# Constants made between the first stages, adjacency copied by the scalar engine, branch moved behind layer 1

## The chip, the cores and the metric

The kernel runs on one core of one Trainium2 chip. The metric is the device time of one execution in microseconds (us). A core has five engines, each with its own queue of instructions that it works through in order: TensorE (PE in the rows; its weight loads are PEld), VectorE (DVE), ScalarE (ACT), GpSimd (POOL) and SyncE (SP), which here only starts transfers. They wait for one another on semaphores. TensorE has its own granted clock, full or half.

## The reference

`x` has 32 graphs of 512 nodes with 128 features, and `adj` is one 512x512 matrix of zeros and ones that all graphs share. Four layers follow one another, each as `x = layernorm(x + layer(x))`:

```
layer 0: Q = x@q; K = x@k; A = exp(tanh(Q K^T / sqrt(128) / 8) * 8) * adj; out = (A / rowsum(A)) @ x @ v
layer 1: xh = elu(x@Wi+bi); e = sigmoid(tgt_i + src_j + be) * (adj + 0.005*(adj == 0))
         out = [elu([e@xh, xh*rowsum(e)]@Wn + bn), xh] @ Wm + bm
layer 2: Chebyshev terms of L = I - D^-1/2 adj D^-1/2: relu(sum_k T_k(L) x W_k + bias)
layer 3: five gated steps on m = adj@h: z, r, candidate h
```

## The kernel before, in words

Four graphs are in flight at once, in slots 0 to 3, and eight rounds of four graphs cover the 32. A graph goes through some sixty stages (`x0`, `query`, `scores01`, `scores23`, `mix` ... for layer 0, `x1`, `xh`, `gates`, `edges`, `agg`, `sums1`, `self`, `out1` for layer 1, `x2`, `cheb01` ... `lap2` for layer 2, `x3` and `m0` to `t4` for layer 3). A table `SCHEDULE` gives each stage a due time and each engine a lag. `body(engine)` sorts the stages of the four slots by these times into one order for that engine, and `run` issues them in that order; everything is unrolled. On TensorE the order is turned so that a round begins with `cheb01` of slot 0 of the round before it. So what TensorE issues for round 0 alone ends with `x2` of slots 0 and 1.

A float32 matrix product is made of parts: a tile is split into a rounded `hi` and the rest `lo`, and three products are added (`three_pass`, L895 to L897). The constants are split in the same way before round 0. This set-up comes first on every engine:

- SP (L350 to L359) loads `adj`, `q`, `k`, the inputs of the four slots `xin`, the gate weights `w3`, `w4`, `w5`, `u3`, `u5` and the Chebyshev weights. ScalarE's queue issues 17 smaller loads (L456 to L468), and ScalarE then waits until its 15 loads counted by `s_small` have landed and VectorE's set-up is done.
- TensorE transposes `q`, `k` and the adjacency (L890), multiplies q and k (L909), transposes the gate weights (L912, L915) and sums the flag (L918). It then waits for `s_setup` and `s_flag`, loads the flag into a register, and branches: one body for an adjacency whose rounded rest `adjT_lo` is zero everywhere (`exact`), another one that also multiplies by `adjT_lo`.
- VectorE does the rest (L631 to L685) one after the other: the row sums `degree`; four copies of the transposed adjacency out of PSUM (L636); `adjT_hi` and `adjT_lo` (L638, L639); the flag (L641, L642); the sum of the weights' halves (L645); the gate weights, Chebyshev weights, `Wi`, `Wn`, `v`, the biases, and last the product `qk_hi`, `qk_lo` (L682 to L684). Only then `s_setup` becomes 1.
- GpSimd makes `dinv`, and after the flag the matrix `edge_mask` (L389, L391).

Round 0 begins when VectorE has finished: every engine has a `wait_ge(s_setup, 1)` in front of its first stage.

```
            pe.wait_ge(s_small, 16 * 15)
            pe.wait_ge(s_setup, 1)
            pe.wait_ge(s_flag, 1)
            inexact = pe.value_load(flag[0:1, 0:1])
```

Stages that the change touches on VectorE: `scores` multiplies exp'd scores by `adjT` (L718), `sums0` ends layer 0's mean (L729, L734), `x1` and `x2` make `xT_lo` (L688), `spread` takes mean and variance (L698, L705), `edges` applies `edge_mask` (L762), `sums1` multiplies the row sums by `H` (L767).

Of the kernel before, what the change touches and what calls it, by code (L numbers as in the profile page):

```python
# [23 lines left out]
F32 = mybir.dt.float32  # L24
# [5 lines left out]
P = 128  # L30
SLOTS = 4
# [113 lines left out]
def run(engine, stages, r, first=False, last=False):  # L145

    for name, s, behind in body(engine):
        if name in stages and not (first and behind) and not (last and not behind):
            stages[name](s, r - behind)
# [20 lines left out]
TURNS, XTS, GTS, NHS, COPIES, PRODUCTS, VECTORS, POOLS = map(len, (TURNED, XT, GT, NH, COPIED, PRODUCT, VECTOR, POOL))  # L170
DS = 129
# [4 lines left out]
def build(nc, x, adj, q, k, v, Wi, bi, We, be, Wn, bn, Wm, bm, cheb_w, cheb_b,  # L176
# [7 lines left out]
    with ExitStack() as ctx:  # L184
# [37 lines left out]
        flag_cols, flag = sb("flag_cols", [P, 1]), sb("flag", [1, 1], mybir.dt.int32)  # L222
# [64 lines left out]
        s_mask = sem("s_mask")  # L287
# [58 lines left out]
        def _(sp):  # L346
# [6 lines left out]
            for s in range(SLOTS):  # L353
                sp.dma_start(xin[s][:, :, :], xg[s]).then_inc(loaded[s], 16)
# [3 lines left out]
            sp.dma_start(u_in[:, 1, :], u5_w).then_inc(s_gru, 16)  # L358
            sp.dma_start(c_in[:, :, :], cheb_w.rearrange("k a c d -> c (k a) d")).then_inc(s_cheb, 16)  # L359
# [13 lines left out]
        def _(pool):  # L373
# [19 lines left out]
            pool.wait_ge(s_setup, 1)  # L393
# [60 lines left out]
        def _(act):  # L454
            for g, b in enumerate((w3_b, w4_b, w5_b, u3_b, u5_b)):
                act.dma_start(gate_bias[:, g:g + 1], col(b)).then_inc(s_small, 16)  # L456
# [7 lines left out]
            act.dma_start(v_sb[:, :], v).then_inc(s_small, 16)  # L464
# [37 lines left out]
            def stage_scores01(s, r):  # L502
                scores(s, r, (0, 1))
# [44 lines left out]
            def stage_cheb01(s, r):  # L548
                cheb(s, r, (0, 1))
# [67 lines left out]
        def _(dve):  # L617
# [34 lines left out]
            link(nc.vector.tensor_tensor(five[:, G_ZR, :], five[:, 3, :], five[:, G_R, :], ALU.subtract))
            split_const(Gw_hi[:, :, :], Gw_lo[:, :, :], five[:, 0:3, :])
            split_const(U3_hi[:, :], U3_lo[:, :], five[:, 4, :])
            dve.wait_ge(s_cheb, 16 * 3)
            nc.vector.tensor_tensor(c_sum[:, 0, :], c_in[:, 0, :], c_in[:, 1, :], ALU.add)
            nc.vector.scalar_tensor_tensor(out=c_sum[:, 1, :], in0=c_in[:, 2, :], scalar=4.0, in1=c_in[:, 1, :],
                                           op0=ALU.mult, op1=ALU.add)
            link(nc.vector.tensor_scalar(c_sum[:, 2, :], c_in[:, 2, :], 2.0, None, ALU.mult))
            link(nc.vector.tensor_tensor(c_sum[:, 0, :], c_sum[:, 0, :], c_in[:, 2, :], ALU.add))  # L660
            split_const(C_hi[:, :, :], C_lo[:, :, :], c_sum)
            split_const(Wi_hi[:, :], Wi_lo[:, :], Wi_in)
# [490 lines left out]
```

## Time and profile before

| | |
|---|---|
| runs | 1994.95, 1992.78, 1995.90 us, median 1994.95 |
| profiled execution | 1990.77 us |
| its span from first to last instruction | 1988.7 us |
| busy in the span | PE 1842.6 (93%), PEld 1433.9 (72%), DVE 1467.0 (74%), ACT 1353.1 (68%), POOL 917.8 (46%) |

The time of the profiled execution lies 2.07 us above its span. Busy time of TensorE counts a matmul from its start to a modelled end, so neighbours overlap. An idle stretch of an engine is put down to the instruction whose end released it. All times in the rows are in us from the start of the span.

### The profile page before, as it was taken

The numbers are of one execution on the slowest core, as the hardware profiler recorded it, in microseconds if no ns is written. First come the engines' busy times: TensorE is split into PE (matmuls) and PEld (weight loads), VectorE is DVE, ScalarE is ACT, GpSimd is POOL, SyncE is SP. The second block draws the span as 40 slices with busy tenths as digits, with TensorE's granted clock in tenths as the row PEclk, the third lists the DMA queues.
The fourth block names the chain that finished last, engine by engine and source line by source line (L and its number), as shares of the span: only waits on it lengthen the run. The fifth ranks groups of instructions, "written<-read, shape, count | busy, mean of one in ns | idle before, by whom it ended". The sixth has DMA issues, their size and how long they took to land.

```text
span 1988.7 us, 26575 instructions
## 1 busy us (share of the span) xinstructions
PE 1842.6 (93%) x9419; PEld 1433.9 (72%) x9419; DVE 1467.0 (74%) x3054; ACT 1353.1 (68%) x2689; POOL 917.8 (46%) x1009
## 2 busy tenths in 40 slices
PE   2999998999988999889998999989999899999997
PEld 2767776777767778577785877858778677776775
DVE  6787677866887667876688667886677876778666
ACT  0766678576775767667685667866668666685666
POOL 2354444444454453644436344363444544435444
PEclk6999999999999999999999999999999999999999
DMA  2000001000010000100000000100001000000000
GB/s 70 22 1 1 1 1 43 1 1 1 1 43 1 1 1 6 38 1 1 1 17 27 1 1 0 44 1 1 1 1 44 1 1 1 1 22 1 1 1 22
DMA packets 13480, 20.94 MB, mean 11 GB/s; under 512 B 2721, under 2 KB 5025, under 8 KB 13217
## 3 DMA queue, kind: packets, MB, share of 16 engines
q1 hardware_dynamic: 10768, 18.68, 2.8%
q8 instruction: 76, 1.25, 0.3%
q10 hardware_dynamic: 2576, 0.53, 0.1%
q14 instruction: 60, 0.48, 0.1%
HBM read 10.82 MB, written 8.39 MB: 10 GB/s over the span
## 4 chain that ended last, share of the span: by engine, by line
PE 71%; DVE 14%; ACT 6%; POOL 6%; issue 2%; DMA 0%; DVEq 0%; SPq 0%; ACTq 0%; POOLq 0%
PE psA L1068 7%; PE psA L1069 7%; PE psA L1098 7%; PE psB L895 5%; PE psB L896 5%; PE psB L897 5%; PE psA L890 5%; PE psA L895 4%; PE psA L896 3%; PE psA L897 3%; PE psB L966 3%; PE psA L966 3%; DVE E L762 2%; ACT X L480 2%; DVE stat L698 2%
## 5 line engine op out<-in xcount | busy, mean ns | idle before, releaser
L439 POOL TENSOR_TENSOR S<-S,H 128x512 f32<-128x512 f32 x160 | 221.5, 1384 | 450.3 <-ACT S L582 450.3
L1068 PE MATMUL psA<-adjT_hi,nh_hi 128*128 128x512 f32 x640 | 266.3, 416 | 10.0 <-ACT H L568 10.0
L480 ACT ACTIVATE X<-X,shift,rstd 128x128 f32<-128x128 f32 x512 | 210.4, 501 | 90.0 <-POOL shift L410 89.0
L1069 PE MATMUL psA<-adjT_hi,nh_lo 128*128 128x512 f32 x640 | 253.1, 395 | 0.0
L434 POOL TENSOR_TENSOR xT_lo<-H,xT_hi 128x512 fp32r<-128x512 f32 x160 | 217.8, 1374 | 72.5 <-ACT xT_hi L590 40.4
L850 DVE SCALAR_TENSOR_TENSOR E<-E 128x512 f32<-128x512 f32 x160 | 177.1, 1107 | 61.4 <-ACT E L586 59.8
L845 DVE SCALAR_TENSOR_TENSOR E<-E,H 128x512 f32<-128x512 f32 x160 | 126.4, 790 | 115.8 <-ACT E L576 115.4
L405 POOL TENSOR_TENSOR neg_mean<-zero_cols,mv 128x4 f32<-128x4 f32 x128 | 28.7, 224 | 346.3 <-DVE mv L705 345.4
L688 DVE TENSOR_TENSOR gT_lo<-psA,gT_hi 128x512 fp32r<-128x512 f32 x160 | 108.9, 689 | 94.1 <-ACT gT_hi L572 94.1
L1098 PE MATMUL psA<-E,u5T 128*128 128x512 f32 x320 | 164.4, 595 | 3.2 <-DVE E L845 3.2
L580 ACT ACTIVATE E<-psB,z_bias 128x512 f32<-128x512 f32 x160 | 110.3, 689 | 78.4 <-PE psB L1092 77.3
L1068 PEld LDWEIGHTS psA<-adjT_hi,nh_hi 128*128 128x128 f32 x640 | 120.4, 188 | 44.9 <-DVE nh_lo L688 15.3
L576 ACT ACTIVATE E<-psB,r_bias 128x512 f32<-128x512 f32 x160 | 110.1, 688 | 59.7 <-PE psB L897 59.0
L854 DVE SCALAR_TENSOR_TENSOR H<-E,S 128x512 f32<-128x512 f32 x160 | 141.9, 887 | 5.5
L572 ACT CAST gT_hi<-psA 128x512 fp32r<-128x512 f32 x160 | 92.5, 590 | 76.5 <-PE psA L1069 76.4
L408 POOL TENSOR_TENSOR rstd<-rstd,neg_half 128x4 f32<-128x4 f32 x128 | 136.7, 1068 | 10.0
L1069 PEld LDWEIGHTS psA<-adjT_hi,nh_lo 128*128 128x128 f32 x640 | 120.5, 188 | 28.3 <-issue 3.8
L762 DVE SCALAR_TENSOR_TENSOR E<-E,edge_mask 128x512 f32<-128x512 f32 x128 | 124.7, 1033 | 0.1
L586 ACT ACTIVATE E<-psA,hv_bias 128x512 f32<-128x512 f32 x160 | 109.5, 684 | 13.8 <-PE psA L1098 11.7
L993 PE MATMUL psA<-E,U 128*128 128x512 f32 x256 | 116.8, 599 | 0.0
L698 DVE BATCH_NORM_STATS2 stat<-X 128x6 f32<-128x128 f32 x512 | 110.8, 279 | 1.4
L525 ACT ACTIVATE E<-psB,src_bias 128x512 f32<-128x512 f32 x128 | 77.5, 688 | 49.5 <-DVE src_bias L755 26.5
(226 smaller groups left out, 5317.2 us busy)
## 6 DMA issues: line engine op xcount, KB each, us to landing
xin<-in_x SPq DMA_DIRECT2D x32, 256.0 KB, 3.1
out<-X SPq DMA_DIRECT2D x32, 256.0 KB, 2.0
E<-in_adj SPq DMA_DIRECT2D x1, 1024.0 KB, 5.8
E<-in_L_gnn_w_w SPq DMA_DIRECT2D x3, 128.0 KB, 6.6
E<-in_L_gnn_weight SPq DMA_DIRECT2D x1, 192.0 KB, 5.4
E<-in_L_gnn_u_w SPq DMA_DIRECT2D x2, 64.0 KB, 6.0
Wm_sb<-in_L_gnn_Wm ACTq DMA_DIRECT2D x1, 128.0 KB, 6.0
E<-in_L_gnn_q SPq DMA_DIRECT2D x1, 64.0 KB, 5.6
```

The source lines that it names most:

```text
L434: nc.gpsimd.tensor_tensor(xT_lo[s][:, :], H[s][:, :], xT_hi[s][:, :].bitcast(F32), ALU.subtract).then_inc(pool_done[s], 1)
L439: nc.gpsimd.tensor_tensor(kept[s], kept[s], H[s][:, :], ALU.mult).then_inc(pool_done[s], 1)
L480: last = nc.scalar.activation(X[s][:, t, :], X[s][:, t, :], ACT.Identity, scale=rstd[s][:, t:t + 1], bias=shift[s][:, t:t + 1])
L698: last = nc.vector.bn_stats(out=stat[s][:, t, :], in_=X[s][:, t, :])
L762: nc.vector.scalar_tensor_tensor(out=E[s][:, t, :], in0=E[s][:, t, :], scalar=1.0, in1=edge_mask[:, t, :], op0=ALU.add, op1=ALU.mult).then ...
L850: nc.vector.scalar_tensor_tensor(out=h_new[s], in0=z_gate[s], scalar=1.0, in1=h_new[s], op0=ALU.add, op1=ALU.mult).then_inc(vector_done[s], 1)
L895: nc.tensor.matmul(dst, w_hi, m_hi, start=start, stop=False)
L896: nc.tensor.matmul(dst, w_hi, m_lo, start=False, stop=False)
L897: return nc.tensor.matmul(dst, w_lo, m_hi, start=False, stop=stop)
L1068: nc.tensor.matmul(psA[s][:, :], hi, adjT_hi[:, m, :], start=(m == 0), stop=False)
L1069: last = nc.tensor.matmul(psA[s][:, :], lo, adjT_hi[:, m, :], start=False, stop=(exact and m == TILES - 1))
L1098: nc.tensor.matmul(psA[s][:, :], U5[:, :], rh[s], start=False, stop=True).then_inc(product[s], 1)
```

## The change

VectorE's long set-up is cut into eight parts, counted by `s_setup` under the names of `SETUP`. Only `qk` (now read straight from PSUM) and `v` stay ahead of round 0. The others stand inside VectorE's stages of slots 0 and 1 in round 0: `Wi` and `Wn` ahead of `scores01` of slot 0, `Gw` ahead of `scores01` of slot 1, `C` ahead of `scores23` of slot 0, the mask ahead of `x1` of slot 0 (moved from GpSimd to VectorE), `adjT_hi`, `adjT_lo` and the flag ahead of `sums1` of slot 0, and the biases ahead of `x2` of slot 0. The flag is taken from a maximum and a minimum of `adjT_lo`. Each stage of another engine that reads a constant first waits for its part, in round 0 only. ScalarE copies the adjacency and the gate weights out of PSUM. SP loads `xin` of slots 1 to 3 behind the gate weights, and ScalarE's queue loads `v` first. TensorE's branch stands behind `x2` of slot 1, and the stages ahead of it are issued once for both bodies.

```diff
+SETUP = {name: n + 1 for n, name in enumerate(["qk", "Wi", "Wn", "Gw", "C", "mask", "adj", "bias"])}
 # SP
-            for s in range(SLOTS):
-                sp.dma_start(xin[s][:, :, :], xg[s]).then_inc(loaded[s], 16)
+            sp.dma_start(xin[0][:, :, :], xg[0]).then_inc(loaded[0], 16)
...
+            for s in range(1, SLOTS):
+                sp.dma_start(xin[s][:, :, :], xg[s]).then_inc(loaded[s], 16)
 # GpSimd
-            pool.wait_ge(s_flag_cols, 1)
-            nc.gpsimd.tensor_scalar(edge_mask[:, :, :], adjT[:, :, :], 0.0, ALPHA, ALU.is_equal, ALU.mult).then_inc(s_mask, 1)
-            pool.wait_ge(s_mask, 1)
-            nc.gpsimd.tensor_tensor(edge_mask[:, :, :], adjT[:, :, :], edge_mask[:, :, :], ALU.add).then_inc(s_mask, 1)
 # ScalarE
+            for t in range(TILES):
+                act.wait_ge(s_setup_turned, 2 + t)
+                nc.scalar.copy(adjT[:, t, :], psB[t][:, :]).then_inc(s_adjT, 1)
+            act.wait_ge(s_setup_turned, 2 + TILES)
+            nc.scalar.copy(five[:, 3, :], psA[1][:, 0:D]).then_inc(s_gates, 1)
...
             def stage_scores01(s, r):
+                if r == 0 and s == 2:
+                    act.wait_ge(s_setup, SETUP["C"])
 # VectorE
-            for t in range(TILES):
-                dve.wait_ge(s_setup_turned, 2 + t)
-                last = nc.vector.tensor_copy(adjT[:, t, :], psB[t][:, :])
+            dve.wait_ge(s_setup_qk, 1)
+            link(nc.vector.tensor_copy(qk_hi[:, :], psA[3][:, 0:D]))
+            nc.vector.tensor_tensor(qk_lo[:, :], psA[3][:, 0:D], qk_hi[:, :].bitcast(F32), ALU.subtract)
             dve.wait_ge(s_gru, 16 * 5)
             nc.vector.tensor_tensor(w_sum, w_in[:, :, 0, :], w_in[:, :, 1, :], ALU.add).then_inc(s_sum, 1)
+            dve.wait_ge(s_small, 16 * 15)
+            link(nc.vector.tensor_copy(v_hi[:, :], v_sb[:, :]))
+            nc.vector.tensor_tensor(v_lo[:, :], v_sb[:, :], v_hi[:, :].bitcast(F32), ALU.subtract).then_inc(s_setup, 1)
+            def setup_mask():
+                dve.wait_ge(s_adjT, TILES)
+                link(nc.vector.tensor_scalar(edge_mask[:, :, :], adjT[:, :, :], 0.0, ALPHA, ALU.is_equal, ALU.mult))
+                nc.vector.tensor_tensor(edge_mask[:, :, :], adjT[:, :, :], edge_mask[:, :, :], ALU.add).then_inc(s_setup, 1)
+            def setup_adj():
+                link(nc.vector.tensor_copy(adjT_hi[:, :, :], adjT[:, :, :]))
+                nc.vector.tensor_tensor(adjT_lo[:, :, :], adjT[:, :, :], adjT_hi[:, :, :].bitcast(F32),
+                                        ALU.subtract).then_inc(s_setup, 1)
+                dve.wait_ge(s_setup, SETUP["adj"])
+                nc.vector.tensor_reduce(flag_ends[:, 0:1], adjT_lo[:, :, :].bitcast(F32), AX.XY, ALU.max)
+                link(nc.vector.tensor_reduce(flag_ends[:, 1:2], adjT_lo[:, :, :].bitcast(F32), AX.XY, ALU.min))
+                link(nc.vector.tensor_scalar(flag_ends[:, :], flag_ends[:, :], 0.0, None, ALU.not_equal))
+                nc.vector.tensor_reduce(flag_cols[:, :], flag_ends[:, :], AX.X, ALU.max).then_inc(s_flag_cols, 1)
             def stage_x1(s, r):
+                if r == 0 and s == 0:
+                    setup_mask()
                 turn(s, r, "x1")
             def stage_sums1(s, r):
+                if r == 0 and s == 0:
+                    setup_adj()
             def stage_x2(s, r):
+                if r == 0 and s == 0:
+                    setup_bias()
                 turn(s, r, "x2")
+                if r == 0 and s == 0:
+                    dve.wait_ge(s_flag_sum, 1)
+                    nc.vector.tensor_copy(flag[:, :], psB[s][0:1, 0:1]).then_inc(s_flag, 1)
 # TensorE
-            pe.wait_ge(s_setup, 1)
-            pe.wait_ge(s_flag, 1)
-            inexact = pe.value_load(flag[0:1, 0:1])
+            pe.wait_ge(s_const, 4 + SLOTS)
+            pe.wait_ge(s_adjT, TILES)
+            pe.wait_ge(s_gates, 5)
+            pe.wait_ge(s_setup, SETUP["qk"])
...
+            run("tensor", all_stages(True), 0, first=True, part=0)
+            pe.wait_ge(s_flag, 1)
+            inexact = pe.value_load(flag[0:1, 0:1])
             with pe.If(inexact == 0):
```

`setup_Wi` (2 instructions), `setup_Wn` (5), `setup_Gw` (5), `setup_C` (6) and `setup_bias` (6) hold the instructions that stood in the old set-up for these constants, in the same shapes.

## Rows read from the trace of the kernel before

**Rows 1.** Page, part 4: the chain that ended last, by engine.

```profile
PE 71%; DVE 14%; ACT 6%; POOL 6%; issue 2%; DMA 0%; DVEq 0%; SPq 0%; ACTq 0%; POOLq 0%
```

**Rows 2.** Windows by engine: window, length, busy us (instructions), PE clock, DMA share, GB/s.

```profile
0.00:38.35 38.35, 5.49 (x27) 4.89 (x27) 28.18 (x46) 0.00 (x0) 14.03 (x17) 0.69 0.31 91
...
80.00:100.00 20.00, 15.22 (x59) 8.77 (x58) 16.70 (x34) 13.36 (x29) 11.88 (x13) 0.91 0.05 15
100.00:120.00 20.00, 19.37 (x70) 10.71 (x69) 18.81 (x29) 9.12 (x18) 14.80 (x8) 1.00 0.00 1
...
180.00:200.00 20.00, 20.00 (x89) 14.97 (x88) 14.16 (x18) 14.83 (x27) 10.46 (x8) 1.00 0.00 0
```

**Rows 3.** Timeline of the set-up: start, us, engine, line, operation, count, idle before.

```profile
2.60 2.79 SPq L354 DMA_DIRECT2D xin<-in_x  x4
...
11.11 0.47 ACTq L468 DMA_DIRECT2D Wn<-in_L_gnn_Wn  x1
...
12.49 1.23 DVE L638 CAST adjT_hi<-adjT 128x2048 fp32r<-128x2048 f32 x1
13.75 2.29 DVE L639 TENSOR_TENSOR adjT_lo<-adjT,adjT_hi 128x2048 fp32r<-128x2048 f32 x1
...
17.34 2.29 DVE L642 TENSOR_REDUCE flag_cols<-edge_mask 128x1 f32<-128x2048 f32 x1
19.66 0.56 DVE L645 TENSOR_TENSOR E<-E 128x384 f32<-128x384 f32 x1
...
20.27 0.90 PE L912 MATMUL psA<-ident,E 128*128 128x128 f32 x3 [8.33 <-DVE E L645]
...
27.26 4.49 POOL L391 TENSOR_TENSOR edge_mask<-adjT,edge_mask 128x2048 f32<-128x2048 f32 x1
27.42 4.75 DVE L628 TENSOR_TENSOR Gw_lo<-E,Gw_hi 128x384 fp32r<-128x384 f32 x1
...
33.92 0.56 DVE L628 TENSOR_TENSOR C_lo<-E,C_hi 128x384 fp32r<-128x384 f32 x1
...
37.15 0.29 DVE L684 TENSOR_TENSOR qk_lo<-E,qk_hi 128x128 fp32r<-128x128 f32 x1
...
38.39 1.94 PE L890 MATMUL psA<-ident,xin 128*128 128x128 f32 x8 [16.66 <-DVE qk_lo L684]
39.58 1.28 ACT L474 ACT_TABLE_LOAD   x1 [39.58 <-PE psA L890]
```

**Rows 4.** The load of tile Wn, last issued by ScalarE's queue: issue to landing.

```profile
DMA to landing us min/median/max: 5.5/5.5/5.5
```

**Rows 5.** Timeline of ScalarE in round 0: a score tile, a small copy.

```profile
59.89 0.63 ACT L497 ACTIVATE E<-psA 128x512 f32<-128x512 f32 x1
...
87.96 0.25 ACT L517 COPY U<-psB 128x129 f32<-128x129 f32 x1
```

**Rows 6.** Timeline of VectorE in round 0, same columns.

```profile
60.18 2.68 DVE L718 TENSOR_TENSOR E<-E,adjT 128x512 f32<-128x512 f32 x4
...
81.75 0.68 DVE L688 TENSOR_TENSOR xT_lo<-psA,xT_hi 128x512 fp32r<-128x512 f32 x1
...
88.61 1.03 DVE L755 TENSOR_SCALAR src_bias<-U,be_sb 128x4 f32<-128x4 f32 x1 [2.58 <-ACT U L519]
...
102.89 0.68 DVE L767 TENSOR_TENSOR S<-psB,H 128x512 f32<-128x512 f32 x1
...
110.61 5.42 DVE L762 SCALAR_TENSOR_TENSOR E<-E,edge_mask 128x512 f32<-128x512 f32 x4
...
121.47 0.74 DVE L745 TENSOR_SCALAR U<-U 128x512 f32<-128x512 f32 x1 [1.43 <-ACT U L534]
```

**Rows 7.** Window of TensorE alone: busy us (instructions), clock, DMA share, GB/s.

```profile
94.00:96.00 2.00, 2.00 (x3) 0.50 0.00 0
```

**Rows 8.** Timeline of TensorE: mix of slot 0, and cheb01 of slot 0.

```profile
64.11 1.95 PE L966 MATMUL psA<-xv,E 128*128 128x129 f32 x16
...
131.74 0.45 PE L895 MATMUL psA<-C_hi,xT_hi 128*128 128x384 f32 x1 [1.71 <-DVE xT_lo L688]
```

More of the change, by code:

```diff
@@ L142, in body, with run @@
     return order
[L145 to L149, printed above, removed]
+def run(engine, stages, r, first=False, last=False, part=None):
+    order = [(name, s, behind) for name, s, behind in body(engine)
+             if name in stages and not (first and behind) and not (last and not behind)]
+    if part is not None:
+        cut = ([name for name, _, _ in order] + ["lap1"]).index("lap1")
+        order = order[:cut] if part == 0 else order[cut:]
+    for name, s, behind in order:
+        stages[name](s, r - behind)
 TURNED = {"x0": 1, "x1": 2, "x2": 3, "x3": 4, **{f"h{k}": 5 + k for k in range(STEPS)}}
@@ L502, in stage_scores01 @@
             def stage_scores01(s, r):
+                if r == 0 and s == 0:
+                    act.wait_ge(s_degree, 1)
+                if r == 0 and s == 1:
+                    act.wait_ge(s_setup, SETUP["qk"])
+                if r == 0 and s == 2:
+                    act.wait_ge(s_setup, SETUP["C"])
                 scores(s, r, (0, 1))
@@ L574, in stage_r @@
             def stage_r(s, r, k):
+                if r == 0 and k == 0:
+                    act.wait_ge(s_setup, SETUP["bias"])
                 act.wait_ge(product[s], PRODUCTS * r + PRODUCT[f"r{k}"])
@@ L652, in _ @@
[L652 to L658, printed above, removed]
@@ new lines, in setup_Wi, with setup_Wn @@
+            def setup_Wi():
+                dve.wait_ge(s_cheb, 16 * 3)
+                link(nc.vector.tensor_copy(Wi_hi[:, :], Wi_in))
+                nc.vector.tensor_tensor(Wi_lo[:, :], Wi_in, Wi_hi[:, :].bitcast(F32), ALU.subtract).then_inc(s_setup, 1)
+            def setup_Wn():
+                nc.vector.tensor_scalar(Wn1s[:, 0:D], Wn_in, 0.5, None, ALU.mult)
+                nc.vector.tensor_copy(Wn1s[:, D:DS], We_sb[:, 0:1])
+                dve.wait_ge(s_const, 4 + SLOTS)
+                nc.vector.tensor_scalar(Wn2[:, :], Wn2[:, :], 0.5, None, ALU.mult)
+                nc.vector.tensor_copy(ones_r[:, :], ones[:, :])
+                nc.vector.tensor_scalar(tgt_rows[:, :], ones[:, :], We_sb[:, 1:2], None, ALU.mult).then_inc(s_setup, 1)
@@ L758, in stage_edges @@
             def stage_edges(s, r):
-                dve.wait_ge(s_mask, 2)
+                if r == 0:
+                    dve.wait_ge(s_setup, SETUP["mask"])
                 for t in range(TILES):
@@ L1014, in stage_x2 @@
                 transpose_tiles(psA[s], lambda t: X[s][:, t, :]).then_inc(turned[s], 1)
+                if r == 0 and s == 0:
+                    pe.wait_ge(s_flag_cols, 1)
+                    nc.tensor.matmul(psB[s][0:1, 0:1], flag_cols[:, :], ones[:, 0:1], start=True, stop=True).then_inc(s_flag_sum, 1)
             def cheb(s, r, tiles):
@@ L1024, in stage_cheb01 @@
             def stage_cheb01(s, r):
+                if r == 0 and s == 0:
+                    pe.wait_ge(s_flag, 1)
+                if r == 0:
+                    pe.wait_ge(s_setup, SETUP["C"])
                 pe.wait_ge(xT_lo_ready[s], XTS * r + XT["x2"])
@@ L1081, in stage_r @@
             def stage_r(s, r, k):
+                if r == 0 and k == 0:
+                    pe.wait_ge(s_setup, SETUP["Gw"])
                 pe.wait_ge(gT_lo_ready[s], GTS * r + GT[f"m{k}"])
@@ L1117, in rounds @@
                     stages[f"t{k}"] = lambda s, r, k=k: stage_t(s, r, k)
-                run("tensor", stages, 0, first=True)
+                return stages
+            def rounds(exact):
+                stages = all_stages(exact)
+                run("tensor", stages, 0, first=True, part=1)
                 for r in range(1, ROUNDS):
```

95 lines of the change are left out of this document (50 added, 45 removed).

## The prediction, made before the changed kernel was run

> **What bounds the kernel now.** I read three views in turn. The chain of waits over the whole span [rows 1] puts 71% on TensorE and only 14% on VectorE. The windows [rows 2] show why: from 180 us on TensorE is busy 20.00 of 20 us and no other engine comes near. So whatever moves the moment at which this steady part begins moves the end by as much. The first 180 us are different. Up to 38.35 us TensorE does 5.49 us of work while VectorE does 28.18 us, one constant after the other; that is the timeline of the set-up [rows 3]. From 80 to 120 us, in layer 1 of round 0, VectorE is busy 16.70 and 18.81 of 20 us, and in the first of these windows TensorE only 15.22. The timeline of VectorE [rows 6] has to be read there for its idle times: 2.58 us before 88.61, 1.43 us before 121.47, and little more. There VectorE sets the pace, and this is where the change puts its work.
>
> **What the change removes.** Now `qk_lo` ends at 37.15 + 0.29 = 37.44 and round 0's first transpose starts at 38.39 [rows 3]. The 0.95 us between them hold the wait, the load of the flag and the branch. I build the new start from the last thing waited for:
> - ScalarE's last load is issued at 11.11 [rows 3] and lands 5.5 us later [rows 4], at 16.6. Its place in the queue is the same, and the bytes in flight ahead of it are the same, so it stays at 16.6.
> - VectorE waits for that before `v_hi` and `v_lo`: two 128x128 operations of at most 0.29 [rows 3], 0.6 with the link. `s_setup` is 1 at 17.2.
> - The rest is earlier. The gate weights lose three `xin` loads in front of them, of 2.79/4 = 0.70 us of issue each, so I estimate them landed by 13; w_sum 0.56 and five transposes (three take 0.90, so about 1.5) end at 15.1 [rows 3]. ScalarE is free of its issues at 11.11 + 0.47 = 11.58, loads its table (1.28), and copies the adjacency: four tiles of at most 0.63 [rows 5], by 15.4. Five small copies of about 0.25 [rows 5] end at 16.7. Half a microsecond of cover is left; if the copies cost twice that, the start moves by 0.7.
> - No branch stands there now, so TensorE starts at 17.3 instead of 38.39: **21.1 us** earlier.
>
> The table load is hidden too. Now it stands between x0's transposes and the first copy (39.58 to 40.87) [rows 3], with every engine waiting on it: **1.3 us** more. Together 22.4 us. GpSimd's `edge_mask` operations go away; where one of them ran, a 128x384 subtraction took 4.75 us, against 0.56 us for the same shape alone [rows 3], so the old set-up held some 4 us of such slowing, all inside the 21.1.
>
> In sentences of their own: the Trainium skill (ScalarE: Activation LUTs, What ACT_TABLE_LOAD costs) gives a switch of tables 1283 ns plus a drain of about 1380 ns. The row shows the first part, and the copy behind it begins at once, at 40.87. By the page 1.4 us more would go and the sum would be 11.0 instead of 9.6; I go by the row.
>
> **What it puts back.** Times are old ones; each part is shifted by what came before it.
> - `Wi` and `Wn` (seven small operations, each at most 0.29, 1.4 together) and `Gw` (five, 1.8) fall into VectorE's gaps in layer 0, where ScalarE's tanh and exp are the slower: 0.
> - `C` is four small operations of at most 0.29 and a cast and a subtraction of 0.56 or less: 2.0 us in front of `scores23` of slot 0, which begins at 60.18 [rows 6]. `mix` of slot 0, at 64.11 on TensorE [rows 8], still finds its tiles: 60.18 + 2.0 + 1.3 = 63.5. But ScalarE's `scores01` of slot 2, at 59.89 [rows 5], now waits until 62.2, and behind it stand its other score tiles and the first norm. ScalarE has about half a microsecond of idle time before the norm. The bounds are 0 and 2.3; TensorE is busy with the mixes meanwhile, and following slot 0's chain to `x1` I get **0.5**.
> - The mask: a 128x2048 operation with one tensor input (1.23) and one with two (2.29) [rows 3], **3.6** with the link. It stands in front of `x1` of slot 0, which VectorE runs at 81.75 [rows 6], just behind the last `sums0`, with TensorE waiting and the mean and variance of slot 3 behind it. Nothing hides it. The idle 2.58 us before 88.61 is a round trip over TensorE and ScalarE and shifts with it. Bounds: 1.0 (that idle absorbs it) and 4.5 (GpSimd works beside it).
> - `adjT_hi`, `adjT_lo`, two reductions and two tiny operations: 1.23 + 2.29 + 2 x 2.29 + 0.3 = 8.4 us, in front of `sums1` of slot 0 at 102.89 [rows 6]. From there to 110.61 + 5.42 = 116.03, VectorE has no idle time. Behind it wait slot 3's `elu`, the gates of slot 2 and with them TensorE's `agg`. What comes back: the gates behind it run without GpSimd beside them (four of them took 5.42 us at 110.61, against 2.7 for four other operations of the same width with two inputs at 60.18 [rows 6]), about 2 us. The idle 1.43 us at 121.47 may give some back. Bounds 5 and 9.5; I take **6.5**.
> - Biases and branch: six tiny operations, 0.55 us, before `x2` of slot 0; then the flag is copied, and TensorE waits, loads it and branches, with every later stage queued behind it. `cheb01` of slot 0 started at 131.74, as soon as `xT_lo` was made [rows 8]. Now it starts after 0.55, a copy of 0.15 and the 0.95 of above: 1.6 later. The next slots' norms come at their own times, so a part is absorbed: **1.2**; bounds 0.5 and 2.5.
> - TensorE's clock. After the thin stretch around 82 to 94 us the granted clock was 0.50 at 94 to 96 [rows 7], the lower of its levels, 1.2 GHz. The mask and the adjacency each make such a stretch longer. One more spell of this kind, some 4 us long, costs 2 us of matmuls, half of it on the path: **1.0**; bounds 0 and 4.
>
> Sum: 0.5 + 3.6 + 6.5 + 1.2 + 1.0 = 12.8 put back against 22.4 removed: 9.6 us less. Rounds 1 to 7 are as before. The profiled execution took 1990.77, so 1981.2 for one like it. That execution lies 4.2 below the median of the runs, 1994.95, and the forecast for the median is 1994.95 - 9.6 = **1985.4**.
>
> **Rivals.**
> - *Layer 1 absorbs more.* VectorE's idle times there are paid out in full, and the adjacency part costs its lower bound. Then 0 + 1.0 + 5 + 0.5 + 0 = 6.5 comes back: -15.9, 1979.1. For it: 2.58 and 1.43 us of idle. Against it: these are waits for VectorE's own results of a stage before, seen over two other engines.
> - *The branch refetches.* Behind the branch the stages that follow have to be fetched before TensorE goes on, in the middle of a running pipeline, where the old branch had the whole set-up to itself. The nearest row for such a transfer is 5.5 us [rows 4]: -9.6 + 5.5 - 0.4 = -4.5, 1990.5. Against it: 0.95 us held the old wait and branch together, and the taken body is still the one that follows directly. In a sentence apart: the Trainium skill (Runtime: NRT & Kernel Launch, Instruction fetch mechanics) says that a taken branch out of the fetched window waits for a fetch; the trace so far shows only the 0.95.
> - *The late start and the dear upper bounds.* A tail load lands 2 us later behind the three moved `xin` loads and the terms take 1.0 + 4.5 + 9.5 + 2 + 2 = 19: 22.4 - 2 - 19 = 1.4 less, 1993.5, no change that can be told.
> - *Slower: the clock stays low through layer 1.* TensorE's two new waits, 3.6 us and some 7 us, let the clock fall at 81, and it never finds enough work to rise before 131. TensorE is busy 15.22 + 19.37 of the 40 us from 80 to 120 [rows 2], by estimate 42 us up to 131. At half clock that is 84 us in a stretch of 50: 34 too many, of which 11 lie inside the stalls that the sum has already. The clock term becomes 23 in place of 1.0: -9.6 - 1.0 + 23 = 12.4 us slower, 2007.4. It turns into a loss from the point where the low spells of this stretch cost 10.6 us, that is, cover some 21 us of busy TensorE. Against it: the clock came back by itself within the busy stretch at 96 us.
>
> **How the numbers follow.** A difference of over 0.2%, 4 us, is what a measurement can tell from none. Forecast (6 to 13 us less) 0.56; absorbs more 0.13; refetch 0.12; upper bounds 0.12; slower by the clock 0.07. The first two are faster, and of the refetch about three quarters lie beyond 4 us, with a little of the upper bounds: 0.80. Same 0.13: the rest of the refetch and most of the upper bounds. Slower 0.07. The range goes from 1978.5 (the absorbing case) to 1992.0, which takes in the refetch and leaves most of the last two out.
>
> **What would show it.** In the changed profile: x0's first transpose at 17 to 18 us, ScalarE's table load near 12 us; a 128x2048 operation pair on VectorE between `sums0` of slot 3 and `x1` of slot 0 with TensorE idle for 5 us; four more in front of `sums1` of slot 0 with some 6 us of idle TensorE; and `cheb01` of slot 0 near 131.74 - 9.6 + 0.4 = 122.5 us. A gap of more than 2 us between the flag's copy and `cheb01` speaks for the refetch; windows at 0.50 all over layer 1 for the clock. The forecast is wrong if the start comes after 20 us, or if the steady part begins more than 15 or less than 5 us earlier than it did.

## The result, and the profile after

The changed kernel took 1988.89 us (median of 8 runs, 1987.35 to 1990.01) against 1994.38 (8 runs, 1990.44 to 1996.10): ratio 0.9971, 95% interval 0.9962 to 0.998, or 5.5 us less. A second set of runs (E1 below) gave 1988.1 against 1995.27, ratio 0.9964 (0.995 to 0.9978). The forecast was 1985.4, 9.6 us less, in a range of 1978.5 to 1992.0: the direction and the mechanism hold, and the gain is 57% of the forecast in the first set of runs and 75% in the second.

The chain of waits of the changed kernel and its windows by engine, which answer to [rows 1] and [rows 2]:

```profile
PE 69%; DVE 15%; ACT 8%; POOL 5%; issue 2%; DMA 1%; ACTq 1%; DVEq 0%; POOLq 0%
```

```profile
0.00:17.00 17.00, 5.83 (x25) 5.17 (x25) 4.11 (x7) 4.20 (x10) 2.10 (x15) 1.00 0.68 205
17.00:38.00 21.00, 19.95 (x99) 17.78 (x100) 9.99 (x25) 12.66 (x24) 0.00 (x0) 1.00 0.00 1
...
80.00:100.00 20.00, 12.35 (x38) 7.31 (x37) 18.95 (x19) 6.92 (x14) 11.07 (x5) 0.83 0.01 1
100.00:120.00 20.00, 18.75 (x96) 12.45 (x95) 16.34 (x44) 8.79 (x17) 12.24 (x16) 1.00 0.00 0
...
180.00:200.00 20.00, 20.00 (x89) 15.29 (x88) 13.05 (x18) 14.13 (x26) 9.48 (x8) 1.00 0.00 1
```

TensorE now works 5.83 us in the first 17 us. The price stands in the row from 80 to 100 us, where VectorE is busy 18.95 of 20 us and TensorE 12.35, at a mean clock of 0.83. From 180 us on it is the old picture.

One column has to be read with care. In this profile the clock stands at 1.00 all through layer 0, yet the matmuls of layer 0 are slow at first:

```profile
20.58 0.63 PE L944 MATMUL psB<-xT_lo,qk_hi 128*128 128x512 f32 x1
...
30.32 0.40 PE L944 MATMUL psB<-xT_lo,qk_hi 128*128 128x512 f32 x1
```

In the old kernel's profile the same product takes 0.63 us where the column says 0.50. The column of E1, E5 and E8 is at 1.00 in layer 0 as well, over matmuls of 0.63 us. So wherever this text speaks of the low clock in layer 0, it goes by the length of the matmuls; from 60 us on, length and column agree in the stretches shown here.

The set-up in order of time, answering to [rows 3]:

```profile
11.93 0.46 ACTq L469 DMA_DIRECT2D Wn<-in_L_gnn_Wn  x1
...
12.42 1.28 ACT L472 ACT_TABLE_LOAD   x1 [12.42 <-issue]
...
16.78 0.29 DVE L660 TENSOR_TENSOR v_lo<-v_sb,v_hi 128x128 fp32r<-128x128 f32 x1
...
17.44 1.94 PE L938 MATMUL psA<-ident,xin 128*128 128x128 f32 x8 [1.92 <-DVE v_lo L660]
```

VectorE in round 0, answering to [rows 6] (start, us, line, operation, count, idle before):

```profile
60.87 1.58 DVE L693 TENSOR_SCALAR edge_mask<-adjT 128x2048 f32<-128x2048 f32 x1
62.49 2.29 DVE L694 TENSOR_TENSOR edge_mask<-adjT,edge_mask 128x2048 f32<-128x2048 f32 x1
64.70 0.68 DVE L716 TENSOR_TENSOR xT_lo<-psA,xT_hi 128x512 fp32r<-128x512 f32 x1
...
83.28 0.22 DVE L793 TENSOR_SCALAR src_bias<-U,be_sb 128x4 f32<-128x4 f32 x1
83.41 1.22 DVE L697 CAST adjT_hi<-adjT 128x2048 fp32r<-128x2048 f32 x1
84.66 4.33 DVE L698 TENSOR_TENSOR adjT_lo<-adjT,adjT_hi 128x2048 fp32r<-128x2048 f32 x1
89.02 2.29 DVE L701 TENSOR_REDUCE flag_ends<-adjT_lo 128x1 f32<-128x2048 f32 x1
91.22 2.27 DVE L702 TENSOR_REDUCE flag_ends<-adjT_lo 128x1 f32<-128x2048 f32 x1
...
93.81 0.68 DVE L808 TENSOR_TENSOR S<-psB,H 128x512 f32<-128x512 f32 x1
...
102.10 3.56 DVE L801 SCALAR_TENSOR_TENSOR E<-E,edge_mask 128x512 f32<-128x512 f32 x4
```

The subtraction at 84.66 took 4.33 us, against 2.29 in the old set-up [rows 3]. GpSimd (POOL) was at work beside it:

```profile
83.43 3.40 POOL L399 TENSOR_TENSOR S<-E 128x1024 f32<-128x1024 f32 x1 [0.63 <-DVE E L801]
86.91 3.19 POOL L401 TENSOR_TENSOR S<-S 128x512 f32<-128x512 f32 x1
```

GpSimd's first sum ends at 86.83, and the subtraction ends 2.16 us after that, about its usual length; GpSimd's second sum, which took 1.41 us at 78.52, then took 3.19. The times fit that each of the two engines waited while the other worked.

And TensorE, the first stage behind each of the three new waits; the last answers to [rows 8]:

```profile
65.53 0.77 PE L943 MATMUL psB<-xT_hi,Wi_hi 128*128 128x512 f32 x1 [5.57 <-DVE xT_lo L716]
...
94.54 2.07 PE L1053 MATMUL psA<-S,Wn 128*128 128x512 f32 x2 [6.67 <-DVE S L808]
...
123.78 0.66 PE L943 MATMUL psA<-C_hi,xT_hi 128*128 128x384 f32 x1 [3.01 <-DVE flag L825]
```

Read by differences to the old profile, these rows give the sum. x0 comes at 17.44 in place of 38.39: 20.95 us earlier. Query of slot 0 comes at 19.99 in place of 42.31, 22.3 earlier. VectorE's `x1` of slot 0 comes at 64.70 in place of 81.75: 17.0 earlier, since the mask's 3.83 us (60.87 to 64.70) stand in front of it. `sums1` of slot 0 comes at 93.81 in place of 102.89: 9.1 earlier. The last `edges` tile of slot 3 ends at 105.66 in place of 116.03: 10.4 earlier. `cheb01` comes at 123.78 in place of 131.74: 8.0 earlier. The first stores are issued 7.5 us earlier (300.66, 308.19).

### The profile page after: what moved, and what is told of

It reads as the page before. It is cut to its first block, busy times and chain, and to the rows that moved or that the text cites. A ratio compares the mean times of both kernels' runs of the same rounds, so it can differ in the third digit from the quotient of the medians.

```text
span 1987.5 us, 26577 instructions
## 1 busy us (share of the span) xinstructions
PE 1853.0 (93%) x9419; PEld 1441.6 (73%) x9419; DVE 1458.5 (73%) x3048; ACT 1356.0 (68%) x2698; POOL 908.7 (46%) x1007
## 4 chain that ended last, share of the span: by engine, by line
PE 69%; DVE 15%; ACT 8%; POOL 5%; issue 2%; DMA 1%; ACTq 1%; DVEq 0%; POOLq 0%
PE psA L1128 7%; PE psA L1129 7%; PE psA L1160 7%; PE psB L943 5%; PE psB L945 5%; PE psB L944 5%; PE psA L938 5%; PE psA L943 3%; PE psA L945 3%; PE psA L944 3%; PE psA L1044 2%; DVE E L801 2%; DVE stat L726 2%; PE psB L1013 2%; PE psA L1013 2%; ACT X L489 2%
## 5 line engine op out<-in xcount | busy, mean ns | idle before, releaser
L406 POOL TENSOR_TENSOR neg_mean<-zero_cols,mv 128x4 f32<-128x4 f32 x128 | 28.5, 223 | 355.2 <-DVE mv L733 354.4
L605 ACT ACTIVATE E<-psA,hv_bias 128x512 f32<-128x512 f32 x160 | 109.4, 684 | 13.8 <-PE psA L1160 11.6
```

## The experiments

Milestones of every kernel from its profile (us), and its median time (the old kernel's in the same set of runs behind it). "mask" is the first `edges` operation of slot 0, "cheb01" that of slot 0:

| kernel | x0 | query | mix | xh | mask | sums1 | cheb01 | median | old kernel |
|---|---|---|---|---|---|---|---|---|---|
| old | 38.39 | 42.31 | 64.11 | 82.49 | 90.67 | 102.89 | 131.74 | 1994.38 | |
| changed | 17.44 | 19.99 | 42.60 | 65.53 | 73.52 | 93.81 | 123.78 | 1988.89 | 1994.38 |
| E1 changed again | 18.28 | 20.83 | 42.68 | 65.60 | 73.72 | 94.01 | 123.50 | 1988.10 | 1995.27 |
| E2 parts in front | 28.23 | 30.78 | 52.38 | 71.33 | 79.15 | 89.24 | 120.76 | 1987.02 | 1995.27 |
| E3 dummy matmuls | 18.25 | 20.80 | 42.67 | 65.53 | 73.72 | 94.00 | 122.69 | 1985.52 | 1995.27 |
| E4 no flag | 17.99 | 20.54 | 42.65 | 65.58 | 73.58 | 89.07 | 118.01 | 1983.71 | 1995.27 |
| E5 old again | 38.68 | 42.60 | 66.81 | 85.19 | 93.39 | 103.48 | 133.38 | 1995.19 | 1994.54 |
| E6 copies alone | 41.01 | 43.65 | 65.80 | 84.17 | 92.34 | 102.44 | 132.35 | 1997.17 | 1994.54 |
| E7 mask on GpSimd | 27.69 | 30.24 | 52.64 | 71.74 | 79.59 | 101.12 | 130.42 | 1995.65 | 1994.54 |
| E8 parts in gaps | 18.01 | 20.63 | 42.37 | 61.62 | 69.45 | 79.54 | 110.81 | 1973.64 | 1994.54 |
| E9 GpSimd later | 18.55 | 21.10 | 45.31 | 64.42 | 72.04 | 92.32 | 121.70 | 1986.68 | 1996.46 |
| E10 early start | 14.96 | 18.62 | 43.02 | 62.03 | 69.87 | 79.96 | 111.39 | 1972.03 | 1996.46 |

**E1 and E5: the same two kernels again.** They are there because the two first profiles end only 1.2 us apart (spans 1988.7 and 1987.5). No edit in either.

> The changed kernel again, unaltered. Its profiled execution began the steady part 7.5 us earlier than the old kernel's, but ended only 1.2 us earlier, and the medians differ by 5.5 us. Theory 1: the loss between is spells of low TensorE clock that fall where they like in each execution (five in rounds 1 to 7 in the changed kernel's profile, three in the old one's). Then this profile has the same milestones up to 135 us (x0 at 17.4, x1 of slot 0 on VectorE at 64.7, sums1 at 93.8, cheb01 at 123.8, each within 0.5 us), another number of low spells, and an end 4 to 9 us before 1988.7. Rival: rounds behind the moved branch are slower by themselves: rounds without a low spell take 241.4 us or more in place of 240.95, and the end is 1 to 3 us before 1988.7. Time against the old kernel in both: 0.996 to 0.998.

> The old kernel again, unaltered, for a second profile. The medians of changed and old kernel differ by 5.5 to 7.2 us and the steady part begins 7.5 us earlier, but the two first profiles end only 1.2 us apart. Theory 1: the old kernel's first profiled execution was a lucky one (1990.8 us where the median is 1995). Then this one has cheb01 of slot 0 at 131.7 again, six rounds between the stores of 1450 to 1453 us together in place of the 1448.2 of the first, and a span near 1993. Rival: rounds are slower in the changed kernel by themselves. Then this profile has 1448 us again, and the median time near 1995 has another cause behind the last round.

E1 kept every milestone from mix on within 0.5 us, and its x0 came 0.84 later. Its end was nearer to the rival: 1986.7, 2.0 us before the first, with a shortest round of 241.42. E5 bears on that. The six rounds between stores took 1448.2 us together in the old kernel's first profile and 1453.5 in E5; in the changed kernel they took 1453.5 and 1451.9. So the difference between the first two profiles is no effect of the change: the old kernel's first profiled execution, at 1990.77, was a lucky one, and E5's, at 1998.65, an unlucky one. A small effect stays open. The three profiles without the moved branch (old, E5, E6) took 1450.9 us for the six rounds on average, the nine others 1452.3, each with a spread of some 3 to 5 us; and the shortest round was 240.93 to 241.57 in the three and 241.19 to 241.54 in the nine. Up to two microseconds of the time may be lost there, and no run separates them from chance. The expectation for E5 had a span near 1993 and `cheb01` at 131.7; it got 1996.6 and 133.38, so the old milestones too move by 1.6 us between executions. Its last slow matmul began at 53.3 us, against 48.5 in the first. A pair of profiles thus compares stages well and ends badly; the times are for the end.

**E2: the mask and adjacency parts in front of round 0 again**, all else as changed.

```diff
             dve.wait_ge(s_gru, 16 * 5)
             nc.vector.tensor_tensor(w_sum, ...).then_inc(s_sum, 1)
+            setup_mask()
+            setup_adj()
             dve.wait_ge(s_small, 16 * 15)
...
             def stage_x1(s, r):
-                if r == 0 and s == 0:
-                    setup_mask()
             def stage_sums1(s, r):
-                if r == 0 and s == 0:
-                    setup_adj()
```

> The changed kernel with the mask part and the adjacency part (with the flag's reductions) moved back in front of round 0 on VectorE; all else stays. Theory 1: in layer 1 of round 0 VectorE sets the pace, so work that stands there costs its full length, just as in front. Then the start moves from 17.4 to about 28.5 us (3.6 + 8.4 less the half microsecond of cover), layer 1 gets back 3.8 + 10.4 - 1.5 us, cheb01 of slot 0 comes at 123.8 - 1.5 = 122 us, and the time is that of the changed kernel or 1 to 2 us less (1987 to 1989). Rival: layer 1 hides half of the parts, so in front they cost more: cheb01 at 129 us and a time 5 us above the changed kernel's, equal to the old one's.

Round 0 starts 10.8 us later than in the changed kernel and yet reaches `cheb01` 3.0 us before it. The time is 1.1 us below E1's, whose range it touches, so as times they are about the same. VectorE's subtraction in front, and the windows of layer 1:

```profile
20.21 2.29 DVE L694 TENSOR_TENSOR adjT_lo<-adjT,adjT_hi 128x2048 fp32r<-128x2048 f32 x1
```

```profile
80.00:100.00 20.00, 18.19 (x60) 9.76 (x59) 19.76 (x25) 12.53 (x24) 13.87 (x8) 1.00 0.01 1
100.00:120.00 20.00, 16.35 (x93) 11.42 (x91) 17.09 (x55) 8.65 (x19) 13.19 (x20) 1.00 0.00 0
```

In front the subtraction took 2.29 us; in layer 1, beside GpSimd, 4.33. The clock is 1.00 in both windows, where the changed kernel had 0.83 in the first; E2's low spell comes behind 120 us. The theory stands, and is even short: the parts delay the start by 10.8 us in front, and in layer 1 they cost 13.8.

**E3: matmuls that nobody reads in TensorE's three idle stretches.**

```diff
+            def fill(bank, count):
+                for _ in range(count):
+                    nc.tensor.matmul(bank[:, :], qk_hi[:, :], gT_hi[0][:, :], start=True, stop=True)
 # calls: ahead of xh of slot 0 fill(psB[0], 22); ahead of self of slot 0 fill(psA[3], 27); ahead of the flag's wait fill(psB[1], 10)
```

> The changed kernel with matmuls whose product nobody reads, put where TensorE stood idle in round 0: 22 in front of xh of slot 0, 27 in front of self of slot 0, 10 in front of the wait for the flag. Theory 1 (a low clock behind the three stalls costs about 2.5 us on the path: 0.7 + 1.3 + 0.75 by the lengths of the matmuls behind them): the granted clock stays full from 28 to 135 us, cheb01 of slot 0 comes near 122 and x2 of slot 2 with it, and the time is 1.5 to 3 us below the changed kernel's. Rival: VectorE sets the pace there and hides slow matmuls: the clock stays full, but the time moves by less than 0.7 us. A third way: the dummies delay the stage behind them by up to 1 us each, and the time grows.

Windows of TensorE alone over the three stretches (length, busy us, clock, DMA share, GB/s), in the changed kernel and then in E3:

```profile
62.00:70.00 8.00, 4.36 (x16) 0.57 0.10 31
...
93.00:101.00 8.00, 6.46 (x16) 0.59 0.00 0
...
122.00:128.00 6.00, 4.22 (x18) 0.72 0.01 3
```

```profile
62.00:70.00 8.00, 6.53 (x32) 1.00 0.11 33
...
93.00:101.00 8.00, 7.40 (x27) 1.00 0.00 0
...
122.00:128.00 6.00, 5.29 (x32) 1.00 0.00 0
```

The clock stays full. `sums1` does not move (94.00 against 94.01), so before it VectorE hides the slow matmuls; behind it `cheb01` of slot 0 comes 0.8 us earlier, `cheb01` of slot 2 3.1 us earlier (125.90, 129.04), and the stores 3.3 us earlier than E1's (298.19, 301.52). The time is 2.6 us below E1's; one of the five runs reaches E1's range, so with five runs each the 2.6 may be 1 to 4. So the low clock of layer 1 and behind it costs the changed kernel about 2.5 us, where the forecast had 1.0.

**E4: the flag left out.** The two reductions, the flag's small operations, its matmul and copy, the wait, the load and the branch are gone, and only the body for a zero rest is there.

> The changed kernel without the test of the adjacency: the two reductions and the two small operations behind them, the flag's matmul, copy and wait, the load of the register and the branch are left out, and only the body for a zero rest is there. Theory 1: the reductions cost their full length of 4.8 us in front of sums1, the flag's copy, load and branch another 1.0 us in front of cheb01, and a low clock spell behind them 0.7: 5.5 to 6.5 us below the changed kernel's time, near 1983. Rival: only part of VectorE's work is on the path (2 to 3 us), or the branch costs more than 2 us (then cheb01 moves by more than 7 us against 123.8).

```profile
84.70 4.33 DVE L698 TENSOR_TENSOR adjT_lo<-adjT,adjT_hi 128x2048 fp32r<-128x2048 f32 x1
```

```profile
118.01 0.41 PE L936 MATMUL psA<-C_hi,xT_hi 128*128 128x384 f32 x1 [2.32 <-DVE xT_lo L712]
```

`sums1` comes 4.94 us before E1's and `cheb01` 5.5 us. The time is 4.4 us below E1's, short of the 5.5 to 6.5 that were expected, though its five runs spread over 6 us. The subtraction takes its 4.33 us here as well. The branch is cheap: in the changed kernel the flag's copy ends at 122.93 and `cheb01` starts 0.85 us later, as long as it took at the start of the old kernel (0.95, [rows 3]).

**E6: the scalar engine's copies alone, on the old kernel.**

```diff
 # ScalarE: the copies, as in the change
...
 # VectorE
-            for t in range(TILES):
-                dve.wait_ge(s_setup_turned, 2 + t)
-                last = nc.vector.tensor_copy(adjT[:, t, :], psB[t][:, :])
-            link(last)
+            dve.wait_ge(s_adjT, TILES)
...
```

> The old kernel with one part of the change alone: the scalar engine copies the adjacency and the gate weights out of PSUM, so its table load comes in the set-up; VectorE's chain stays. Theory 1: VectorE's chain waits for the copies (ready at about 15.8 instead of 12.45) and saves its five small copies (1.2) and the table load behind x0 (1.3): the chain ends 2 us later, x0 comes at 40.5, query at 43.1, 0.8 us later than in the old kernel, and the time is the old one's within 1.5 us. Rival: the copies are what makes the change faster, with 3 us or more below the old kernel.

```profile
15.00 1.23 DVE L645 CAST adjT_hi<-adjT 128x2048 fp32r<-128x2048 f32 x1 [5.52 <-ACT adjT L472]
...
41.01 1.94 PE L892 MATMUL psA<-ident,xin 128*128 128x128 f32 x8 [16.77 <-issue]
```

VectorE starts its cast at 15.00 in place of 12.49 [rows 3]. x0 comes 2.6 us later and query 1.3 later, since the table load is out of the way. The time is 2.6 us above the old kernel's (ratio 1.0013, 1.0004 to 1.0022), somewhat more than the 1.5 us that were allowed. So this part alone loses a little; it pays only because in the changed kernel nothing in front of round 0 needs the adjacency on VectorE.

**E7 and E9: the mask on GpSimd in layer 0.** E7 lets GpSimd begin as soon as the adjacency is copied, E9 adds one wait for `qk` and `v`.

```diff
+            pool.wait_ge(s_adjT, TILES)
+            pool.wait_ge(s_setup, SETUP["qk"])     # E9 only
+            nc.gpsimd.tensor_scalar(edge_mask[:, :, :], adjT[:, :, :], 0.0, ALPHA, ALU.is_equal, ALU.mult).then_inc(s_mask, 1)
+            pool.wait_ge(s_mask, 1)
+            nc.gpsimd.tensor_tensor(edge_mask[:, :, :], adjT[:, :, :], edge_mask[:, :, :], ALU.add).then_inc(s_mask, 1)
...
             def stage_x1(s, r):
-                if r == 0 and s == 0:
-                    setup_mask()
```

> The changed kernel with the two mask operations on GpSimd again, in layer 0 of round 0, where GpSimd stands idle from 11 to 51 us. Theory 1: the mask's 3.8 us in front of x1 of slot 0 are on the path, and the 12 us of GpSimd's work stretch VectorE's operations beside it, but between 16 and 30 us VectorE waits for others most of the time: mix at 42.6 to 45, xh of slot 0 at 65.5 - 3.8 + up to 2 us, and the time 2 to 4 us below the changed kernel's, near 1985. Rival: VectorE's waits for its port put as much back in layer 0 as they take from layer 1: xh of slot 0 at 65 or later, time as the changed kernel's.

> The kernel with the mask on GpSimd, but GpSimd begins it only when VectorE has made qk and v, at about 17.3 us. With the start at 15.5 it had blocked two 128x128 operations of VectorE in SBUF for 5.5 and 4.6 us. Theory 1: only operations that read two operands or run at double rate in SBUF are blocked, and those that VectorE has to do between 17 and 29 us (xT_lo and gT_lo) read one operand from PSUM and are not: x0 at 17.5, mix at 42.6, xh of slot 0 at 62, time 3 to 4 us below the changed kernel's, near 1984.5. Rival: every operation of VectorE beside GpSimd's is blocked: mix at 46 us or later and the time above the changed kernel's.

E7's set-up in order of time, then E9's VectorE and GpSimd:

```profile
15.50 7.10 POOL L395 TENSOR_SCALAR edge_mask<-adjT 128x2048 f32<-128x2048 f32 x1 [4.73 <-ACT adjT L476]
...
17.18 5.50 DVE L663 CAST v_hi<-v_sb 128x128 fp32r<-128x128 f32 x1 [3.32 <-DMA Wn<-in_L_gnn_Wn]
22.68 4.49 POOL L397 TENSOR_TENSOR edge_mask<-adjT,edge_mask 128x2048 f32<-128x2048 f32 x1
22.71 4.61 DVE L664 TENSOR_TENSOR v_lo<-v_sb,v_hi 128x128 fp32r<-128x128 f32 x1
```

```profile
20.36 1.49 DVE L721 TENSOR_TENSOR xT_lo<-psA,xT_hi 128x512 fp32r<-128x512 f32 x2 [2.17 <-ACT xT_hi L488]
23.40 0.69 DVE L721 TENSOR_TENSOR gT_lo<-psB,gT_hi 128x512 fp32r<-128x512 f32 x1 [1.56 <-ACT gT_hi L503]
...
28.62 1.56 DVE L669 CAST Wi_hi<-E 128x128 fp32r<-128x128 f32 x1
```

```profile
18.36 7.10 POOL L396 TENSOR_SCALAR edge_mask<-adjT 128x2048 f32<-128x2048 f32 x1 [7.45 <-DVE v_lo L665]
25.54 4.54 POOL L398 TENSOR_TENSOR edge_mask<-adjT,edge_mask 128x2048 f32<-128x2048 f32 x1
```

My expectation for E7 missed: the loss is not in layer 0 but in front of it. Two 128x128 operations of 0.23 and 0.29 us took 5.50 and 4.61, each ending where a GpSimd operation ended. x0 came 9.4 us later than E1's, and the time is 1.1 us above the old kernel's of its set, where E1 was 7.2 below; neither theory nor rival had that. E9 shows what is blocked: beside the same GpSimd operations, `xT_lo` and `gT_lo`, which read one operand from PSUM, took their usual 0.69, and the cast at 28.62, SBUF to SBUF, ended just when GpSimd did. From mix to xh E9 needs 19.1 us in place of E1's 22.9: the mask's 3.8 us on the path. Mix itself came 2.6 us later than E1's, behind matmuls of layer 0 that ran at the low clock until about 32 us, against 27 in E1; the forecasts of 42.6 for mix and 62 for xh missed by 2.7 and 2.4 us. Whether GpSimd's work has a part in that longer spell, no run here shows. Its ratio to the old kernel is 0.9953 (0.9939 to 0.9966), which is not told apart from E1's.

**E8: the parts one by one in VectorE's gaps of layer 0.**

```diff
             def stage_x0(s, r):
+                if r == 0 and s == 0:
+                    dve.wait_ge(s_adjT, TILES)
+                    link(nc.vector.tensor_copy(adjT_hi[:, :, :], adjT[:, :, :]))
+                if r == 0 and s == 2:
+                    nc.vector.tensor_tensor(adjT_lo[:, :, :], ...).then_inc(s_setup, 1)
             def stage_query(s, r):
+                if r == 0 and s == 3:
+                    setup_Gw()
+                if r == 0 and s == 0:
+                    link(nc.vector.tensor_scalar(edge_mask[:, :, :], adjT[:, :, :], 0.0, ALPHA, ALU.is_equal, ALU.mult))
             def stage_scores01(s, r):
                 if r == 0 and s == 0:
+                    nc.vector.tensor_tensor(edge_mask[:, :, :], ...).then_inc(s_setup, 1)
...
                 if r == 0 and s == 1:
-                    setup_Gw()
+                    setup_C()
             def stage_scores23(s, r):
+                if r == 0:
+                    last = flag_tile(s)   # max and min of one tile of adjT_lo
...
             def stage_x1(s, r):
-                if r == 0 and s == 0:
-                    setup_mask()
             def stage_sums1(s, r):
-                if r == 0 and s == 0:
-                    setup_adj()
```

> The changed kernel with the adjacency and mask parts one operation at a time in VectorE's gaps of layer 0: the cast in front of x0 of slot 0, the mask's first operation in front of query of slot 0, the subtraction in front of x0 of slot 2, the mask's second in front of scores01 of slot 0, the eight reductions of one tile each in pairs in front of scores23 of each slot; the Chebyshev constants and then the gate weights one stage earlier. Theory 1: the gaps of 1.5 to 2.6 us before 31 us hold these operations for at most 1 us together, the reductions cost up to 1.5 us, and layer 1 loses 3.8 + 10.4 - 1.5 us and its two low clock spells: cheb01 of slot 0 at 109 to 112 us and the time near 1976. Rival: VectorE sets the pace in layer 0 too: then mix and x1 come later by half of the 12 us, cheb01 at 115 to 118, time near 1982.

```profile
17.55 1.22 DVE L739 CAST adjT_hi<-adjT 128x2048 fp32r<-128x2048 f32 x1
19.89 1.41 DVE L716 TENSOR_TENSOR xT_lo<-psA,xT_hi 128x512 fp32r<-128x512 f32 x2 [1.11 <-ACT xT_hi L483]
21.21 1.22 DVE L749 TENSOR_SCALAR edge_mask<-adjT 128x2048 f32<-128x2048 f32 x1
23.00 0.69 DVE L716 TENSOR_TENSOR gT_lo<-psB,gT_hi 128x512 fp32r<-128x512 f32 x1 [0.57 <-ACT gT_hi L498]
23.61 2.28 DVE L741 TENSOR_TENSOR adjT_lo<-adjT,adjT_hi 128x2048 fp32r<-128x2048 f32 x1
...
28.15 2.28 DVE L760 TENSOR_TENSOR edge_mask<-adjT,edge_mask 128x2048 f32<-128x2048 f32 x1
```

VectorE still waits between them (1.11 and 0.57 us in these rows), so the four large operations cost nothing: mix comes at 42.37, before the changed kernel's. `cheb01` comes 13.0 us before the changed kernel's, and the time is 1973.64 against 1994.54, ratio 0.9901 (0.9885 to 0.9916). It beats both kernels. The same work that cost 13 us by `cheb01` when it stood in layer 1 is hidden in layer 0, and with it the low spells behind it.

**E10: E8, and round 0 no longer waits for the small loads.** `v` has a semaphore of its own, and TensorE's waits in front of round 0 stand at the stages that need them.

> The kernel with the parts in the gaps, and round 0 no longer waits for all small loads: v has a semaphore of its own, TensorE begins x0 of slot 0 behind the gates' transposes, x0 of slot 1 waits for the scalar engine's copies, query for v and the adjacency, and all engines wait for the small loads only before the scores. Theory 1: x0 at 15.7 instead of 18.0, query at 18.3 to 18.8 instead of 20.6, cheb01 of slot 0 about 2 us before 110.8, the time 1.5 to 2.5 us below 1973.6. Rival: the clock's rise decides the pace of layer 0 (between two runs of the changed kernel x0 moved by 0.8 us and mix by 0.1), so an earlier query runs longer at the low clock: mix at 42 us as before and no gain above 0.7 us.

```diff
             def stage_x0(s, r):
+                if r == 0 and s == 1:
+                    pe.wait_ge(s_gates, 5)
...
             def stage_query(s, r):
+                if r == 0 and s == 0:
+                    pe.wait_ge(s_adjT, TILES)
+                    pe.wait_ge(s_setup, SETUP["qk"])
...
             def stage_scores01(s, r):
+                if r == 0 and s == 0:
+                    pe.wait_ge(s_small, 16 * 14)
```

TensorE in E8, then in E10:

```profile
26.26 0.63 PE L960 MATMUL psB<-xT_hi,qk_lo 128*128 128x512 f32 x1
...
28.50 0.40 PE L959 MATMUL psA<-gT_lo,xT_hi 128*128 128x512 f32 x1
```

```profile
29.34 0.63 PE L961 MATMUL psB<-gT_hi,xT_lo 128*128 128x512 f32 x1
...
30.98 0.40 PE L960 MATMUL psB<-xT_lo,qk_hi 128*128 128x512 f32 x1
```

Query comes 2.0 us earlier than in E8, and mix 0.65 later. A 128x512 matmul of one pass takes 0.63 us at the low clock and 0.40 at the full one; E8 has the full clock by 28.5 at the latest, E10 after 30.5. The rival is right for this profile: when the clock rises decides layer 0, not when the queries begin. But this execution, at 1974.51, was the slowest of the four, 2.3 us above the next, so its profile says little of the others. The time is 24.4 us below the old kernel of its own set (ratio 0.9877, 0.9862 to 0.9892) against E8's 20.9; those intervals overlap, so whether E10 is faster than E8 stays open.

## Why the prediction was right, point by point

- **The removed part: right.** 22.4 us were forecast; x0 came 20.95 earlier (20.1 in E1) and query of slot 0 22.3 (21.5 in E1). The last small load was issued at 11.93 in place of 11.11, and `v_lo` ended at 17.07 where I had 17.2. One reading was short: beside GpSimd's `edge_mask` the old set-up held not some 4 us of slowing but 8, in three operations (1.96, 2.62 and 4.75 us in place of 0.28, 0.36 and 0.56). All of it lay inside the removed part, so the sum did not change.
- **`C`: right.** Between mix and the transposes of `x1` of slot 0 on TensorE (55.28 against 76.22) 0.55 us went, against 0.5.
- **The mask: right.** 3.6 forecast, 3.83 found (the first operation took 1.58 beside GpSimd in place of 1.23). E9, where the mask is off VectorE, gives the same 3.8.
- **The adjacency: right in the net, by two errors.** From `edges` of slot 0 to the end of `edges` of slot 3 the lead fell from 17.15 to 10.37, so 6.8 against 6.5. The part lasted 10.4 us where I had 8.4: the subtraction took 4.33 us beside GpSimd, a slowing that a row of the set-up had shown and that I had not applied here. Layer 1 gave 3.6 us back where I had 2: the last four `edges` tiles took 3.56 us in place of 5.42, as forecast, and the old kernel's own slow `agg` of slot 0 at 94 to 98 us [rows 7] ran at the full clock now. That the two errors cancel is luck.
- **Biases and branch: right.** 1.6 forecast at `cheb01`; x2's transposes were 9.34 ahead and `cheb01` 7.96, so 1.4. The branch cost 0.85 with its wait, so no fetch was seen, and that rival falls. By the rule of the Trainium skill (Runtime: NRT & Kernel Launch, Instruction fetch mechanics) a taken branch out of the fetched window would have waited; 0.85 at the new place and 0.95 at the old show no such wait, and no row tells whether the target lay outside it.
- **The clock: the term that was mis-sized.** It was 1.0, for one spell (stretch at the low clock) more. What the lead over the old kernel's first profile lost while the matmuls were slow: 0.8 in layer 0 (22.3 at query, 21.5 at mix; the slow matmuls went on for 7.6 us behind query in place of 6.2; in E1, which started 0.84 us later, nothing was lost there and the lead at mix was 21.4), 1.0 between the end of `edges` and `x2`, where `agg` of slot 3 had to wait for TensorE, and 0.5 in the first `cheb01` stages (7.96 at slot 0, 7.46 at slot 2: 128.38 against 135.84). Products took one and a half times to twice their length behind each of the three waits, at 65.5, 94.5 and 123.8 (0.63 us for 0.40, 2.07 for 1.02, 0.52 for 0.34). E3 removes these three spells and is 2.6 us faster. The rival that the clock stays low all through layer 1 falls: it came back each time.
- **The table load: right by the row.** Query gained 1.4 us more than x0. The Trainium skill (ScalarE: Activation LUTs, What ACT_TABLE_LOAD costs) has a drain of about 1380 ns besides; here nothing of it showed, since the copy behind the load began at 13.71, 0.01 us after its end.

The forecast's sum was 12.8 us put back; by `cheb01` of slot 2 it was 22.3 - 7.5 = 14.8. Of these two us about 1.3 are the clock (2.3 for 1.0); the adjacency, the mask, the branch and `C` have the rest, 0.1 to 0.3 each. The two rivals in which the terms take their lower or upper bounds fall: the mask took 3.8 and the adjacency 6.8. The rest of the distance to 5.5 lies in the times themselves: the two sets of runs say 5.5 and 7.2 us, with intervals of 4 to 8 and 4 to 10, and 7.5 fits both; a small loss in the later rounds stays possible (E1 and E5).

## What to carry to other kernels

Moving set-up work out of the front pays only where it lands in an engine's idle time: 12 us of VectorE's work cost 13 to 14 us in a stage that VectorE paced (E8, E2) and nothing in one where it waited for others (E8). So look for the gaps, by engine and length, before choosing the stage; cut the work to their size. And count, for each new stall of TensorE, the low clock behind it.

## What the runs showed of the hardware

- A VectorE operation that reads and writes SBUF alone can be held up until a GpSimd operation ends: 0.23 us became 5.50 (E7). Operations with one operand in PSUM kept their 0.69 us beside the same GpSimd operation (E9). A long subtraction of two SBUF tiles went from 2.29 (E2) to 4.33 us (E4 and the changed kernel), while a reduction that started at 89.02 beside GpSimd's sum kept its 2.29. GpSimd is held up as well: its sum took 3.19 us in place of 1.41.
- How long TensorE's clock stays low after the start differs between executions of the same kernel: in the two profiles of the old one the last slow matmul began at 48.5 and 53.3 us, and mix of slot 0 came at 64.11 and 66.81.
